# A decoder layer on one core: the out-projection, the last mixing and the first loads in another order

## The diff under test

At the start, Wq and the first x block are loaded in four chunks each, in turn, with a semaphore for each chunk; ScalarE and VectorE split the chunks in the same order, and the first two banks of the projection are made together, chunk by chunk. The raw weights lie elsewhere, so that the loads of k and of the first half of q for block 0 are issued ahead of the write of Wo's parts to DRAM; the first write of the softmax over that place waits for the Wo write.

In the passage, the splitting of block 0's attention output (`out_upper`, `out_lower`) stands before the last two softmax quarters, and its projection has four banks, so it waits for no sum. The scan stands before the norm. The turns, squares and sums of the last block's mixing, and its scaling on GpSimd, are moved into the steps of the first feed-forward block, and the GpSimd bias of block 1 stands before that scaling. The w1 load is in two parts with a semaphore each, with block 1's context and attention output and the dbd load between them.

```diff
+        w_raw = sb("c", "w_raw", [P, 3, KC, D], F32)
+        spot["c"] += G * H * 4
         wo_lo = sb("c", "wo_lo", [P, KC, D], F32R)
         spot["c"] -= KC * D * 4
-        w_raw = sb("c", "w_raw", [P, 4, KC, D], F32)
+        wo_raw = sb("c", "wo_raw", [P, KC, D], F32)
+        wo_hi = sb("c", "wo_hi", [P, KC, D], F32R)
...
-            return ps_o[:] if later(i) else ps_f[:, t % 2, :]
+            return ps_o[:] if later(i) else (ps_f[:, 0, :], ps_f[:, 1, :], ps_t[:], ps_o[:])[t]
...
-                hold(*([(s_ps, at(i, 16, 0))] if later(i) else [(zeroed, 2), (wo_wr, 32)]),
+                hold(*([(s_ps, at(i, 16, 0))] if later(i) else [(zeroed, 2)]),
...
-            qkvo_load(0)
-            sp.dma_start(x_raw[:, 0, :, :], xt_in[0]).then_inc(xa_ld, 16)
+            for k in range(KC):
+                sp.dma_start(w_raw[:, 0, k, :], w_qkvo[0, :, k, :]).then_inc((*wq_part, wraw_ld[0])[k], 16)
+                sp.dma_start(x_raw[:, 0, k, :], xt_in[0, :, k, :]).then_inc((*x_part, xa_ld)[k], 16)
...
+                first_half_load(i)
                 if not later(i):
                     wo_write()
-                first_half_load(i)
...
+            w1_load(0)
+            hold((ot_hi, 1), (ot_lo, 1), (cx_sq, TT))
+            load_first(1)
+            dbd_load(NSB - 1)
+            w1_load(1)
             o_write(NSB - 2)
-            dbd_load(NSB - 1)
             hold((av_ps, at(NSB, 16, 0)))
...
-            hold((ot_hi, 1), (ot_lo, 1), (op_ps, TT), (cx_sq, TT))
-            load_first(1)
...
+            def project_first():
+
+                for k in range(KC):
+                    pe.wait_ge(wtr_lo, k + 1)
+                    pe.wait_ge(xt_lo, k + 1)
+                    for n in range(2):
+                        for w, xx in ((wh, xth), (wh, xtl), (wl, xth)):
+                            last = nc.tensor.matmul(ps_f[:, n, :], w[:, 0, k, n * P:(n + 1) * P], xx[:, 0, k, :],
...
             exps(NSB - 1, 1)
             mixed(NSB - 2, 0)
             mixed(NSB - 2, 1)
-            exps(NSB - 1, 2)
             for k in range(KC):
                 ctx_square(0, k)
+            out_upper(0)
             mixed(NSB - 2, 2)
+            exps(NSB - 1, 2)
             mixed(NSB - 2, 3)
-            out_upper(0)
             exps(NSB - 1, 3)
-            mixed(NSB - 1, 0)
-            mixed(NSB - 1, 1)
+            out_upper(1)
             for t in range(TT):
                 x2_upper(0, t)
-            mixed(NSB - 1, 2)
-            mixed(NSB - 1, 3)
-            out_upper(1)
...
+                    if not later(i) and j < 4:
+                        mixed(NSB - 1, j)
-                    if j == 6:
+                    if j == (6 if later(i) else 9):
...
+                if c == 0 and not later(i):
+                    v.wait_ge(wo_wr, 32)
...
             mixed_turn(NSB - 2, 3)
+            out_lower(0)
+            square_sum(NSB - 2, 2)
             soft_second(NSB - 1, 2)
-            square_sum(NSB - 2, 2)
+            soft_first(NSB - 1, 3)
             square_sum(NSB - 2, 3)
             rms_seed(NSB - 2)
-            soft_first(NSB - 1, 3)
             soft_second(NSB - 1, 3)
             diff_turn(NSB - 1)
-            out_lower(0)
             for t in range(TT):
                 add_projection(0, t)
+            v.wait_ge(dec_ld, 64)
+            scan(0, range(KC))
             x1_norm(0)
-            scan(0, range(KC))
-            mixed_turn(NSB - 1, 0)
-            mixed_turn(NSB - 1, 1)
             for t in range(TT):
                 add_scan(0, t)
-            square_sum(NSB - 1, 0)
-            square_sum(NSB - 1, 1)
             x2_norm(0)
-            mixed_turn(NSB - 1, 2)
-            mixed_turn(NSB - 1, 3)
...
+                    if not later(i):
+                        if j < 2:
+                            mixed_turn(NSB - 1, 2 * j)
+                            mixed_turn(NSB - 1, 2 * j + 1)
+                        if 1 <= j <= 4:
+                            square_sum(NSB - 1, j - 1)
+                        if j == 4:
+                            rms_seed(NSB - 1)
...
             o_scale(NSB - 2)
-            o_scale(NSB - 1)
...
                         add_bias(i + 1, t)
+                if not later(i):
+                    o_scale(NSB - 1)
```

More of the change, by code:

```diff
@@ L156, in program @@
         restart()
-        wo_hi = sb("c", "wo_hi", [P, KC, D], F32R)
+        w_raw = sb("c", "w_raw", [P, 3, KC, D], F32)
+        spot["c"] += G * H * 4
         wo_lo = sb("c", "wo_lo", [P, KC, D], F32R)
         spot["c"] -= KC * D * 4
-        w_raw = sb("c", "w_raw", [P, 4, KC, D], F32)
+        wo_raw = sb("c", "wo_raw", [P, KC, D], F32)
+        wo_hi = sb("c", "wo_hi", [P, KC, D], F32R)
         restart()
@@ L200, in program @@
         xa_ld = sem("xa_ld")
+        wq_part = [sem(f"wq_part{k}") for k in range(KC - 1)]
+        x_part = [sem(f"x_part{k}") for k in range(KC - 1)]
         xt_hi, xt_lo = sem("xt_hi"), sem("xt_lo")
@@ L222, in program @@
         wt_wr = sem("wt_wr")
-        wo_ld, bo_ld, dec_ld, w1_ld = (sem(n) for n in ("wo_ld", "bo_ld", "dec_ld", "w1_ld"))
+        wo_ld, bo_ld, dec_ld = (sem(n) for n in ("wo_ld", "bo_ld", "dec_ld"))
+        w1_ld = [sem(f"w1_ld{n}") for n in range(2)]
         w2_ld = [sem(f"w2_ld{n}") for n in range(2)]
@@ L261, in weight_part, with weight_raw @@
             return w[:, m, k, :] if m < 3 else (wo_hi, wo_lo)[part][:, k, :]
+        def weight_raw(m):
+            return w_raw[:, m, :, :] if m < 3 else wo_raw[:]
         def rsqrt(step, y, x, t1, t2):
@@ L294, in proj_bank @@
         def proj_bank(i, t):
-            return ps_o[:] if later(i) else ps_f[:, t % 2, :]
+            return ps_o[:] if later(i) else (ps_f[:, 0, :], ps_f[:, 1, :], ps_t[:], ps_o[:])[t]
         def scan_bank(i, t):
-            return ps_o[:] if t % 2 and later(i) else ps_t[:]
+            return ps_o[:] if t % 2 else ps_t[:]
         def x2_bank(i, t):
-            return ps_t[:] if t % 2 == 0 else ps_o[:] if later(i) else ps_f[:, 1, :]
+            return ps_o[:] if t % 2 else ps_t[:]
         def phase_a(eng, body):
@@ L413, in qkvo_load @@
             def qkvo_load(m):
-                sp.dma_start(w_raw[:, 3 - m, :, :], w_qkvo[m]).then_inc(wraw_ld[m], 16)
-            qkvo_load(0)
-            sp.dma_start(x_raw[:, 0, :, :], xt_in[0]).then_inc(xa_ld, 16)
+                sp.dma_start(weight_raw(m), w_qkvo[m]).then_inc(wraw_ld[m], 16)
+            for k in range(KC):
+                sp.dma_start(w_raw[:, 0, k, :], w_qkvo[0, :, k, :]).then_inc((*wq_part, wraw_ld[0])[k], 16)
+                sp.dma_start(x_raw[:, 0, k, :], xt_in[0, :, k, :]).then_inc((*x_part, xa_ld)[k], 16)
             qkvo_load(1)
@@ L475, in _, with w1_load @@
             hold((s_ps, at(NSB, 16, 0)))
-            for part in (slice(0, NSB // 2), slice(NSB // 2, NSB)):
+            def w1_load(n):
+                part = slice(n * NSB // 2, (n + 1) * NSB // 2)
                 sp.dma_start(w1[:, part, :, :].rearrange("p i k n -> p i (k n)").bitcast(F32),
-                             w1_scr[part].rearrange("i p n -> p i n")).then_inc(w1_ld, 16)
+                             w1_scr[part].rearrange("i p n -> p i n")).then_inc(w1_ld[n], 16)
+            w1_load(0)
[3 more added lines that the diff above has]
+            w1_load(1)
             o_write(NSB - 2)
-            dbd_load(NSB - 1)
             hold((av_ps, at(NSB, 16, 0)))
@@ L527, in project @@
                         pe.wait_ge(wtr_lo, n + k + 1)
-                    if n == 0 and not later(i):
-                        pe.wait_ge(xt_lo, k + 1)
                     for w, xx in ((wh, xth), (wh, xtl), (wl, xth)):
@@ L586, in w_sums @@
                 nc.tensor.matmul(sums_bank(u, r), blk[:], w_b[:, half(r)], start=True, stop=True).then_inc(wt_ps, 1)
+            def project_first():
[5 more added lines that the diff above has]
+                            last = nc.tensor.matmul(ps_f[:, n, :], w[:, 0, k, n * P:(n + 1) * P], xx[:, 0, k, :],
+                                                    start=(k == 0 and xx is xth and w is wh),
+                                                    stop=(k == KC - 1 and w is wl))
+                        if k == KC - 1:
+                            last.then_inc(f_ps, 1)
             def body(i, par, do_2, do_1):
                 for n in range(12):
-                    project(i, n, par)
+                    if later(i) or n >= 2:
+                        project(i, n, par)
+                    elif n == 0:
+                        project_first()
                     if do_2 and n in AT_MIX:
@@ L613, in out_project @@
                     pe.wait_ge(y_done, at(i, TT, t))
-                elif t >= 2:
-                    pe.wait_ge(y_done, t - 1)
+                elif t == 2:
+                    pe.wait_ge(wt_gs, 4 * NSB)
+                elif t == 3:
+                    pe.wait_ge(av_cp, 4 * (NSB - 1))
                 rows = slice(t * P, (t + 1) * P)
@@ L631, in scan_transpose @@
```

(41 more changed lines are left out.)

## The computation

```python
q = split_qk(x @ Wq.T) * 512 ** -0.5 ; k = split_qk(x @ Wk.T) ; v = heads(x @ Wv.T)   # 32 half heads, 16 heads
att = softmax(einsum('bnqd,bnkd->bnqk', q, k))            # among the heads of one token
diff = att[:, :, :H, :H] - lam * att[:, :, H:, H:]
o = einsum('bnah,bhnd->bnad', diff, v)
o = o * rsqrt(mean(o * o) + 1e-5) * (1 - lam_init)
x = layernorm(x + o.reshape(b, n, 512) @ Wo.T + bo)
r = scan(r = decay * r + ctx * ctx) ; x = layernorm(x + ctx * r)     # as called: q = x, k = v = ctx
h = square(relu(x @ ternary(W_fc).T))                     # hidden size 2048
x = layernorm(x + rms_norm(h) @ ternary(W_proj).T)
```

## Where the time went without the edit

| | before |
|---|---|
| median of 3 runs | 1192.98 us (1192.8 to 1199.27) |
| the profiled execution | 1196.98 us, span 1195.2 us |
| TensorE busy | 1057.2 us (88%) |
| VectorE busy | 920.7 us (77%) |
| ScalarE busy | 569.1 us (48%) |
| GpSimd busy | 268.1 us (22%) |
| mean granted TensorE clock | 0.944 |

### Its profile

How to read it: one execution, slowest core, us unless ns; L and a number is a source line. 1 busy time by engine, 2 the same in 40 slices (tenths; PEclk the granted TensorE clock), 3 DMA queues, 4 the chain that set the end, 5 groups by cost and what they waited for, 6 DMA issues and landing times.

```text
span 1195.2 us, 20366 instructions
## 1 busy us (share of the span) xinstructions
PE 1057.2 (88%) x7008; PEld 834.0 (70%) x7008; DVE 920.7 (77%) x1668; ACT 569.1 (48%) x866; POOL 268.1 (22%) x237
## 2 busy tenths in 40 slices
PE   6799899899998995364899999989989999899995
PEld 5577676676776774253687877878877778788784
DVE  4378888888898989868496795876967968769656
ACT  5323434242424242303466565556665665556673
POOL 6211343334334342141402012030030120300000
PEclk9899999999999997676899998999999999899998
DMA  7967686859687777956300320313023202200001
GB/s 273 282 141 190 129 239 138 251 116 254 133 240 150 207 158 195 212 172 239 101 5 36 71 71 0 70 70 70 0 70 70 70 3 67 71 1 1 36 1 70
DMA packets 165671, 139.71 MB, mean 117 GB/s; under 512 B 139872, under 2 KB 139872, under 8 KB 159456
## 3 DMA queue, kind: packets, MB, share of 16 engines
q1 hardware_dynamic: 94432, 113.57, 34.9%
q10 hardware_dynamic: 71168, 25.17, 8.4%
HBM read 82.09 MB, written 52.43 MB: 113 GB/s over the span
## 4 chain that ended last, share of the span: by engine, by line
PE 47%; DVE 25%; ACT 10%; issue 8%; DMA 4%; SPq 3%; POOL 1%; ACTq 1%; DVEq 0%; POOLq 0%
PE ps_s L684 13%; PE ps_f L668 10%; PE ps_f L531 10%; PE ps_s L548 5%; PE ps_o L619 4%; DVE h_acc L1208 2%; SPq L388 2%; DVE res L1229 2%; DVE row_sum L1008 2%; ACT h_sb L879 2%; DMA w_in<-in_fc_turned 1%; ACT r_sb L873 1%; PE ps_f L619 1%; DMA w_scr<-w_in 1%; PE ps_o L569 1%
## 5 line engine op out<-in xcount | busy, mean ns | idle before, releaser
L668 PE MATMUL ps_f<-x2h,w 128*128 128x512 f32 x512 | 203.9, 398 | 1.6 <-DVE x2l L1189 1.6
L684 PE MATMUL ps_s<-w,hh 128*128 128x512 f32 x500 | 201.7, 403 | 0.0
L668 PE MATMUL ps_f<-x2l,w 128*128 128x512 f32 x512 | 200.5, 392 | 0.0
L684 PE MATMUL ps_s<-w,hl 128*128 128x512 f32 x500 | 199.2, 398 | 0.0
L531 PE MATMUL ps_f<-xth,wh 128*128 128x512 f32 x384 | 160.8, 419 | 13.8 <-DVE xtl L957 9.6
L1197 DVE TENSOR_TENSOR hl<-h_sb,hh 128x512 fp32r<-128x512 f32 x128 | 92.2, 720 | 101.7 <-ACT hh L883 100.1
L1388 POOL TENSOR_TENSOR xb<-xb,bob 128x512 f32<-128x512 f32 x32 | 71.5, 2264 | 436.8 <-DMA xb<-in_x 436.8
L531 PE MATMUL ps_f<-xtl,wh 128*128 128x512 f32 x384 | 151.8, 395 | 0.0
L531 PE MATMUL ps_f<-xth,wl 128*128 128x512 f32 x384 | 151.4, 394 | 0.0
L548 PE MATMUL ps_s<-qbd,k 128*32 128x128 f32 x2048 | 124.8, 411 | 15.7 <-DMA qbd<-q_scr 15.7
L873 ACT ACTIVATE r_sb<-ps_f 128x512 f32<-128x512 f32 x128 | 75.9, 593 | 123.9 <-PE ps_f L668 123.7
(11 more groups left out here) (134 smaller groups left out, 1829.3 us busy)
## 6 DMA issues: line engine op xcount, KB each, us to landing
x_raw<-in_x_turned SPq DMA_DIRECT2D x8, 1024.0 KB, 7.7
q_scr<-f_sb ACTq DMA_DIRECT2D x32, 256.0 KB, 3.9
k_scr<-f_sb ACTq DMA_DIRECT2D x32, 256.0 KB, 2.6
w_scr<-w_in SPq DMA_DIRECT2D x16, 512.0 KB, 5.4
v_scr<-f_sb ACTq DMA_DIRECT2D x32, 256.0 KB, 5.1
k<-k_scr SPq DMA_DIRECT2D x8, 1024.0 KB, 8.0
qbd<-q_scr SPq DMA_DIRECT2D x128, 64.0 KB, 4.1
v<-v_scr SPq DMA_DIRECT2D x64, 128.0 KB, 5.7
```

The costliest lines, as they stand in the source:

```text
L668: last = nc.tensor.matmul(ps_f[:, j % 2, :], w1[:, j // 2, k, (j % 2) * P:(j % 2 + 1) * P], xx[:, k, :], start=(k == 0 and xx is x2h), sto ...
L684: last = nc.tensor.matmul(ps_s[:, t, :], a[:, j % 4, t * P:(t + 1) * P], w2[:, j, :], start=(j == 0 and a is hh), stop=(j == HC - 1 and a ...
```

## Timing with the edit

The kernel now needs 1.2% less time.

| | before | after |
|---|---|---|
| median of 4 runs each | 1195.2 us (1192.8 to 1199.27) | 1178.87 us (1177.31 to 1181.08) |
| ratio of the times, 95% interval | | 0.9878 (0.9847 to 0.9908) |
| profiled execution, span | 1195.2 us | 1175.5 us |
| TensorE busy | 1057.2 us | 1052.0 us (89%) |
| VectorE busy | 920.7 us | 922.2 us (78%) |

The kernel is faster by 1.2%: 0.0122 x 1195.2 = 14.6 us by the ratio (11 to 18 by its interval), 16.3 us by the medians.

A forecast was written before the change was run, and what follows sets the result against it. The prediction took TensorE as the limit behind two waiting places, the first 57 us and the passage from attention to feed-forward. 9 + 20 = 29 us saved, 1193 - 29 = 1164 us, range 1153 to 1180.

The forecast's parts named there:

- the start: First 57 us, where TensorE waits for loads: loading in chunks and q ahead of the Wo write save 9 us together.
- the passage: From attention to feed-forward, about 487 to 579 us: with the first feed-forward steps, about 20 us saved.
- the earlier projection: Block 0's out-projection (14 us) moved into the last softmax, running while VectorE still works: about 11 us saved, not 16.
- the mixing's exit from the passage: Turns and sums of the last mixing, some 5 us on VectorE, leave the chain before the first feed-forward product.
- The order of q: At the start, q loaded ahead of the Wo write, held only by the writing of k: some 7 us sooner.
- The chunks: At the start, one piece of weight and x suffices, so TensorE may start at about 6 us, 3 to 4 sooner.
- the idle 5.07 us at 579.24 us and part of the slow products behind it go: First feed-forward block: with the bias ahead of the GpSimd scaling, TensorE's 5.07 us wait and some slow products vanish.
- The way to no gain: Loads too late for the early projection, ScalarE held in order, attention loop retaking the start: about 1195 us; within 1% 0.07.

## Looking back

### Why the gain was half of the forecast

Forecast were 1164 us (1153 to 1180), 29 us less than before: 9 us at the start and 20 us in the passage and the first feed-forward steps, of which 11 by the earlier projection, 5 by the mixing's exit from the passage and the remaining 4 by the bias ahead of the scaling. Measured were 1178.87 us, 14.6 us less by the ratio and 16.3 us by the medians. The profiled executions differ by 19.7 us: -8.3 us up to the end of the attention loop, -12.9 us from there to the first feed-forward product, +3.2 us in the first feed-forward block, -1.7 us behind it.

**What made the kernel faster.** Two moves carry it. With the q loads alone put back behind the Wo write the kernel took 1183.3 us, and the attention loop ended 7.5 us later. With the projection alone put back behind the softmax, and in both kernels dbd (the softmax result that the mixing multiplies by) loaded first, the first feed-forward product came 7.3 us later; with dbd first the kernel took 1176.55 us, with the late projection 1182.88 us. By the ratios to the kernel before, the first is worth 4 us and the second 6 us; in the first pair the intervals overlap, in the second they do not.

**The start: right in sum, wrong in its parts.** 9 us were forecast, 8.0 us came, and the attention loop passed them on. The order of q gave the 7 us that were forecast. The chunks gave 1, not 3 to 4: the first product came 2.3 us sooner, but the third bank waited 1.55 us for a copy on ScalarE that stands in its list behind the splitting of Wk. I had priced the first product and not the first wait behind it.

**The projection: about right.** 11 us were forecast, net of the sums, the scan and the norm. VectorE's four sums ended 42.6 us after the last mixing of block 6 before (528.70 - 486.09) and 30.6 us after it now (508.41 - 477.81): 12.0 us. Alone it gave 7.3 us in the pair named above; the rest came with the other order around it, which no run took apart. The scan, which follows these sums, was 1.5 us slower and took some of it back.

**The mixing's exit from the passage: half of the 5 us.** The sums that stood before the second norm are gone (2.4 us), but in place of the two turns (1.9 us) VectorE waits 2.06 us for the last mixing on TensorE, because the dbd load stands behind block 1's loads in the queue. With dbd first this wait was gone and the first feed-forward product came 2.0 us sooner.

**The step that failed: "the idle 5.07 us at 579.24 us and part of the slow products behind it go".** The stated reason was right: TensorE had waited there for a bias that stood behind the scaling on GpSimd, and with the bias first and the mixing back in the passage the first feed-forward block fell from 86.05 to 77.95 us, 8.1 us; no run moved the bias alone. What I left out is the price of the moved mixing in its new place. Its turns, squares and sums went into the first five steps of that block as if these had room; VectorE and ScalarE do have idle time there, but each works in order, and the square on ScalarE and the sum on VectorE share one buffer and wait for each other in turn. So the hidden activations, the projection's sum and TensorE came late (idle 1.94 and 3.74 us in place of 5.07 us), and at the end of the block TensorE waited 4.08 us for VectorE in place of 2.38 us. The block took 89.23 us: the mixing costs 11.3 us in it (9.2 us in a second pair of kernels that differ only in this), more than the bias gave. With the squares three steps later the two early waits vanished and 7.7 us were won, but later waits, for the store of the mixing and for VectorE, took 7.3 us of it back. This is the main cause of the shortfall as the traces show it: forecast were 4 us of gain in this block, measured a loss of 3.2 us, so 7 of the 9.3 us that lie between the forecast 29 us and the traces' 19.7 us. Most of the rest is the mixing's exit, 2 to 3 us short.

**Whether the mixing should have moved at all** the runs leave open: put back, the kernel took 1177.77 against 1176.55 us in the pair on one chip with dbd first, and 1175.08 against 1178.87 us without, with intervals that overlap in both. So by the times the mixing's move, forecast to gain 5 us, gave nothing clear of noise. Both places hold it in a wait, for the other engine in the feed-forward steps, for a store (5.11 and 7.76 us) in the passage.

**What stays open.** By the times the gain is 13 to 14 us short of the forecast, by the traces 9.3 us, as the traces differ by 3 to 5 us more than the times; against the medians, 3.4 us of it is that the profiled execution before was 1.8 us slower than its median and the one after 1.6 us faster. In six kernels with the same start, the attention loop ended between 473.77 and 477.81 us, so single traces move by some us there; what moves them was not tried.

The way to no gain that the forecast named, loads too late for the earlier projection, did not come about: the projection started at 485.63 us, 2.4 us after the subtraction that makes its low part began.

### What to carry to other kernels

When work leaves a critical passage, price it again where it lands: on engines that work in order, two short operations that hand one buffer back and forth can hold steps in which each engine looks half idle. After each gain ask for the next wait on the same engine: here the third bank behind the first product, the dbd load behind a longer queue, the store behind the turn. A move that comes out even may still hide two real effects of 8 to 11 us, and only runs with one part put back show them.

### What the runs showed of the hardware

**An issue of a load can take as long as a load.** SyncE's own timeline of the changed kernel:

```profile
488.89 18.75 SPq L464 DMA_DIRECT2D ot<-o_scr x4
507.68 5.40 SPq L396 DMA_DIRECT2D dbd<-dt x8
```

The four issues of block 1's attention output took 18.75 us right behind those of a load of the "up" weights (2048 KB, issued at 487.88 us) and of block 1's context (1024 KB, 488.42 us); with dbd ahead of them and the mixing back, where they came 21 us after the weights' load, the same four took 5.21 us. The dbd data had been ready since about 503.1 us, and its first issue came at 507.68 us. I had counted issues as free.

**VectorE beside GpSimd.** VectorE's timeline of the changed kernel:

```profile
481.20 1.22 DVE L1027 SCALAR_TENSOR_TENSOR sc<-sc,row_max 128x1024 f32<-128x1024 f32 x1
...
493.91 2.33 DVE L1027 SCALAR_TENSOR_TENSOR sc<-sc,row_max 128x1024 f32<-128x1024 f32 x1
...
498.63 1.21 DVE L1037 TENSOR_REDUCE row_sum<-sc 128x32 f32<-128x1024 f32 x1
```

and GpSimd's:

```profile
493.88 6.01 POOL L1418 TENSOR_TENSOR xb<-xb,bob 128x512 f32<-128x512 f32 x4 [37.51 <-DMA xb<-in_x]
...
505.20 5.32 POOL L1390 TENSOR_TENSOR o_sb<-o_sb,o_rs 128x512 f32<-128x512 f32 x4
```

The same operation took 2.33 us beside the bias and 1.22 us without it, and the scan, which began at 508.33 us beside the scaling, took 6.23 us where it had taken 4.76 us (4.75 us with the projection put back, where the scaling had ended before it began); the sum over the rows beside the bias kept its 1.21 us. The Trainium skill, "SBUF — State Buffer", section "Who interferes with whom", states that a VectorE instruction with two inputs in SBUF contends with a GpSimd instruction that reads SBUF, and that a reduce does not on this chip; the trace agrees, with 2.33 and 1.21 us. That GpSimd's scaling came to stand beside the critical scan cost 1.5 us of the projection's gain.

**TensorE's clock.** The granted clock in two stretches of the first feed-forward block (stretch, us, busy time and instructions of TensorE, its weight loads, VectorE, ScalarE and GpSimd, granted clock, DMA share, GB/s):

```profile
549.60:556.00 6.40, 4.20 (x16) 2.85 (x16) 2.98 (x4) 4.24 (x8) 0.00 (x0) 1.00 0.00 0
559.50:564.00 4.50, 4.44 (x12) 3.50 (x13) 2.38 (x5) 3.77 (x6) 0.00 (x0) 0.62 0.00 0
```

Behind the idle 1.94 us the clock stayed at its upper level, 2.4 GHz; behind the idle 3.74 us most of the next twelve products ran at the lower one, 1.2 GHz (0.62 of full speed in the mean). Those twelve took 4.46 us, the next twelve of the same kind 2.72 us, so this wait cost 1.7 us more than its idle time.
